# Which units below the diagonal GpSimd sums for layer b's softmax denominators, and which TensorE takes directly

### What is the reference?

```python
Q = _split_heads(x, H)
K = _split_heads(x @ Wk + bk, H)
V = _split_heads(x @ Wv + bv, H)
...
scores = jnp.einsum('bhqd,bhkd->bhqk', Q, K) + mask
attn = jax.nn.softmax(scores, axis=-1)
o = jnp.einsum('bhqk,bhkd->bhqd', attn, V)
o = o.transpose(0, 2, 1, 3).reshape(B, S, -1)
return x + jax.nn.gelu(o, approximate=False) @ Wf + bf
```

### What was edited?

In jobs 20 to 30 a unit below the diagonal was added up by GpSimd unless its number `kt` in the job left 2 when divided by 3; now it is unless `kt` leaves 3 when divided by 4. The last unit below the diagonal still goes to TensorE directly. Job 31, and the jobs of the first chunk, are as they were.

```diff
-SUMMED = [n for n, (j, kt) in enumerate(UNITS) if JOBS[j][0] == 1 and (j >= 31 or kt % 3 != 2) and kt < TPC * JOBS[j][1] - 1]
+SUMMED = [n for n, (j, kt) in enumerate(UNITS) if JOBS[j][0] == 1 and (j >= 31 or kt % 4 != 3) and kt < TPC * JOBS[j][1] - 1]
```

### What does the profiler show before the change?

One profiled execution on the slowest core, in us unless ns is written; L12 is line 12 of the kernel. 1 busy time (PEld: TensorE's weight loads), 2 busy tenths in 40 slices (PEclk: granted clock), 3 DMA queues, 4 the chain that ended last, 5 costly groups with the idle time before them and its releaser, 6 DMA issues.

```text
span 1200.4 us, 22099 instructions
## 1 busy us (share of the span) xinstructions
PE 1102.5 (92%) x7604; PEld 389.4 (32%) x7604; DVE 853.7 (71%) x2932; ACT 721.6 (60%) x1075; POOL 416.5 (35%) x417
## 2 busy tenths in 40 slices
PE   5888899998998999989899999999999999999898
PEld 2232225222243222422332235322244223422355
DVE  4888887978868987327886766877866876682722
ACT  6655674676647777675455555565555656566551
POOL 3432211410012300122323222863542947485720
PEclk9698999989999999998999999999999999999899
DMA  5415003010003100003002200040000000000000
GB/s 175 140 55 128 1 2 54 15 41 1 1 2 54 54 2 1 2 2 55 1 15 62 33 1 2 14 93 2 2 1 11 1 2 1 11 1 2 1 10 9
DMA packets 36222, 31.75 MB, mean 26 GB/s; under 512 B 4240, under 2 KB 35600, under 8 KB 36112
## 3 DMA queue, kind: packets, MB, share of 16 engines
q1 hardware_dynamic: 36112, 30.36, 10.5%
HBM read 16.33 MB, written 13.63 MB: 25 GB/s over the span
## 4 chain that ended last, share of the span: by engine, by line
PE 68%; issue 14%; DVE 9%; ACT 8%; DMA 1%; POOL 0%; DVEq 0%; SPq 0%; ACTq 0%
PE psum L841 16%; PE psum L823 13%; PE psum L949 8%; PE psum L958 8%; PE psum L800 8%; ACT probs L1060 6%; PE psum L860 6%; DVE above_out L1183 5%; DVE max_parts L1183 2%; PE psum L932 1%; PE psum L922 1%; PE psum L894 1%; PE psum L881 1%; PE psum L988 1%; PE psum L867 1%
## 5 line engine op out<-in xcount | busy, mean ns | idle before, releaser
L1183 DVE CUSTOM_DVE_ANT_0 above_out<-psum,above 128x512 bf16<-128x512 f32 (+3 forms) x1280 | 717.9, 607 | 242.7 <-PE psum L800 237.3
L1060 ACT ACTIVATE probs<-psum 128x512 f32<-128x512 f32 (+5 forms) x853 | 592.5, 716 | 434.5 <-PE psum L823 428.8
L800 PE MATMUL psum<-k_rows,q_rows 48*128 48x512 bf16 (+3 forms) x1280 | 372.6, 361 | 36.7 <-DVE max_parts L1183 28.6
L823 PE MATMUL psum<-q_rows,k_rows 51*128 51x512 bf16 (+3 forms) x1280 | 373.9, 359 | 19.8 <-ACT probs L1060 17.1
L823 PEld LDWEIGHTS psum<-q_rows,k_rows 51*128 51x128 bf16 x1280 | 96.4, 94 | 413.1 <-ACT probs L1060 233.4
L636 POOL TENSOR_SCALAR_AFFINE_SELECT probs<-probs 128x512 f32<-128x512 f32 x128 | 81.3, 635 | 358.7 <-ACT probs L1060 358.5
L651 POOL TENSOR_TENSOR k_rows<-k_rows,probs 128x2048 f32<-128x2048 f32 (+1 forms) x39 | 162.8, 4174 | 41.8 <-ACT probs L1060 38.6
L841 PE MATMUL psum<-probs,va_mem 128*32 128x512 f32 (+3 forms) x1280 | 155.9, 560 | 2.4 <-ACT sums L1067 2.4
L841 PE MATMUL psum<-probs,v_b 128*32 128x512 f32 (+3 forms) x1280 | 152.3, 548 | 1.1 <-ACT sums L1067 1.0
L800 PEld LDWEIGHTS psum<-k_rows,q_rows 48*128 48x128 bf16 x1280 | 90.9, 94 | 134.5 <-DVE max_parts L1183 113.3
L1183 DVE DVE_READ_ACCUMULATOR2_ANT max_parts<- 128x1 f32 x1280 | 105.7, 83 | 0.1
(11 more groups left out here) (94 smaller groups left out, 639.7 us busy)
## 6 DMA issues: line engine op xcount, KB each, us to landing
q_rows<-rows_b_q SPq DMA_DIRECT2D x8, 384.0 KB, 6.2
k_rows<-rows_b_k SPq DMA_DIRECT2D x8, 384.0 KB, 9.8
rows_a_q<-hidden SPq DMA_DIRECT2D x4, 384.0 KB, 2.6
rows_a_k<-hidden SPq DMA_DIRECT2D x4, 384.0 KB, 3.6
q_rows<-rows_a_q SPq DMA_DIRECT2D x16, 96.0 KB, 2.3
k_rows<-rows_a_k SPq DMA_DIRECT2D x16, 96.0 KB, 2.3
w_sb<-in_w SPq DMA_DIRECT2D x2, 768.0 KB, 5.4
q_rows<-rows_a_q SPq DMA_DIRECT2D x4, 384.0 KB, 6.6
```

What stands on the lines that cost most here:

```text
L800: nc.tensor.matmul(bank[RING_BANK[e][0]][:, 0:w], q_rows[rows, (CHUNKS * layer + c) % 2, u, i * P:(i + 1) * P], k_rows[rows, key_slot(laye ...
L823: done = nc.tensor.matmul(bank[score_bank(n, h)][:, 0:w], k_rows[rows, key_slot(layer, kt // TPC), u, kt % TPC * P:(kt % TPC + 1) * P], q_ ...
L1060: nc.scalar.activation(probs[:, n % SLOTS, first:end, 0:w], psum[:, b:b + end - first, 0:w], ACT.Exp, scale=HD ** -0.5 if JOBS[j][0] == 0 ...
L1183: nc.vector.tensor_tensor_reduce(above_out[:, FREED[e] % 2, 0:w], bank[RING_BANK[e][0]][:, 0:w], mask, 1.0, -3e38, ALU.add, ALU.max, max_p ...
```

### What were the times without the change?

| | |
|---|---|
| time, median of 3 runs | 1204.16 us (1202.82 to 1205.64) |
| the profiled execution: its time, its span | 1202.15 us, 1200.4 us |
| PE (TensorE matmul) busy | 1102.5 us, 92% |
| DVE (VectorE) busy | 853.7 us, 71% |
| ACT (ScalarE) busy | 721.6 us, 60% |
| POOL (GpSimd) busy | 416.5 us, 35% |
| L860, direct products with ones | 776 records, 84.6 us |
| L651, additions of GpSimd | 51 records, 215.0 us (162.8 and 52.2) |
| granted TensorE clock, mean | 0.968 of full speed |

### What was expected?

The prediction took TensorE to bound the kernel from layer b's second chunk on: 11.7 us saved less 6 us of waits for GpSimd leaves about 6 us, so 1198 us, range 1191.5 to 1204 us.

### Did it help?

The kernel now needs 2.4% more time.

The changed kernel took 1234.43 us, median of four runs (1228.90 to 1238.74), against 1204.45 us before (1202.82 to 1205.64): a ratio of 1.0236, 95% interval 1.0201 to 1.0272. It is 30 us slower where 6 us less were forecast. Ratios here are estimated from all runs of both kernels, so they differ a little from the quotient of the two medians (1.0249 in this case).

A forecast was written before the change was run, and what follows sets the result against it.

The forecast's parts named there:

- TensorE bounds the kernel, so eleven units taken off it are 11.7 us: From the second chunk on, TensorE sets the end; eleven head groups each lose eight matmul records, 1.06 us, 11.7 us in all.
- GpSimd has the room on average, and lacks it where a norm falls between the additions, about 6 us in three jobs: Waits of 2 to 3 us in two groups of the fourth chunk, 1 to 2 in one of the third; 6 together.
- the masks and the slots: Fourth chunk's last full group: first diagonal mask 4.5 us later; four probability slots give about two steps of patience.
- The forecast's step of 3.4 us: One step of TensorE and ScalarE, estimated at 3.4 us over some eleven steps in the fourth chunk's last full group.
- more than 1.4 us of waits in every one of eleven jobs, behind GpSimd's queue, then 1208 us: Additions of 4.54 us hold up exponentials in all eleven groups, over 1.4 us each; about 1208 us; slower had chance 0.12.

### Why was the prediction wrong?

**Main cause, missed altogether.** The sum had two terms, TensorE's time saved and waits for GpSimd's longer queue; what a GpSimd addition does to VectorE was not in it. The work comes in jobs (four heads, 512 queries), of which the change touches eleven, and it put a second GpSimd addition straight behind the first in each. The first starts when the former job's denominators are done; some 5 us later VectorE copies that job's reciprocals, 512 columns from SBUF to SBUF (L1230). In four jobs the copy now falls into the second addition and is done only when that is: 4.2 to 4.6 us instead of 0.43. TensorE then idles 2.3 to 4.0 us, and its granted clock falls: 0.87 instead of 0.96 and 1.00 in two windows of 40 us that hold such a copy. With the new rule in those four jobs alone the kernel took 1226.6 us against 1203.4 us; with it in the other seven alone, 1211.1 us; and the changed kernel with the copy read from PSUM, where an addition does not touch it, took 1217.9 us instead of 1234.4 us, while the same edit does nothing measurable to the kernel before (ratio 1.0014, 0.9979 to 1.0049).

The Trainium skill, page "SBUF — State Buffer", section "Who interferes with whom", says that VectorE and GpSimd share one pair of SBUF ports, that a copy of VectorE can claim it when it runs in a mode that uses both of its port pairs, and that whoever comes second is blocked for the whole instruction of the first. The trace agrees: the copy ended 0.3 us after the addition in each of the four jobs, and in job 29, where the copy came first by 0.03 us, the addition was the longer one, 4.79 us against 4.53. The same section lets an instruction of VectorE pass that has at most one input in SBUF and runs outside those modes. The sixteen copies with their input in PSUM, all of 0.69 us, behave like that.

**The step "TensorE bounds the kernel, so eleven units taken off it are 11.7 us": wrong.** The price of a unit was right: 88 records fewer took 11.5 us off the group. But a busy share of 93% and 95% over 60 us was read as proof that each microsecond of that engine counts. With eleven direct products left out and nothing put in their place the kernel took 1204.5 us against 1204.4 us. Most of it had only filled a wait: the next matmuls on TensorE, those for the maxima (L800), were waiting for VectorE to free their PSUM banks. In the trace without the products some 3 us came back and were lost again to the clock. The profile before showed the sign, 28.6 us and 113.3 us of idle time ahead of the matmuls and of the weight loads of L800 that VectorE ended. The two overlap, and they are taken over the whole span:

```profile
L800 PE MATMUL psum<-k_rows,q_rows 48*128 48x512 bf16 (+3 forms) x1280 | 372.6, 361 | 36.7 <-DVE max_parts L1183 28.6
...
L800 PEld LDWEIGHTS psum<-k_rows,q_rows 48*128 48x128 bf16 x1280 | 90.9, 94 | 134.5 <-DVE max_parts L1183 113.3
```

**The step "GpSimd has the room on average, and lacks it where a norm falls between the additions, about 6 us in three jobs": right in kind.** With the new rule in the seven jobs that hold those three the loss was 0.74% (0.37 to 1.12), 7.7 us between the medians, with nothing saved against it. The wait named was that for the masks and the slots; the one that shows most is the transpose of the maxima, whose parts GpSimd makes behind its additions: idle time ahead of it that GpSimd ended rose from 0.3 to 10.3 us, weight loads and matmuls counted together. (The forecast's step of 3.4 us is 3.5 by its own sum, 38.45 us over eleven steps; nothing hangs on it.)

**The rival, "more than 1.4 us of waits in every one of eleven jobs, behind GpSimd's queue, then 1208 us": wrong place.** That the kernel could come out slower was right, 1208 us was too low, and the loss is not even: four jobs hold 20.5 of the 26.9 us by which the changed trace is behind.

**The clock was not in the sum.** At a mean of 0.968 over 1200.4 us TensorE spent 77 us at the lower of its two levels, at 0.954 over 1227.0 us 113 us (twice the missing share times the span). The same product of the values took 1.94 us at the lower level (1.2 GHz) and 1.07 us at the higher (2.4 GHz), so 36 us more at the lower level cost up to 36 x (1 - 1.07 / 1.94) = 16 us, if TensorE alone set the pace. The Trainium skill, page "TensorE: Matmul & The Clock Gate", section "Terms", puts the penalty at the throttled time multiplied by the missing share of the clock; an estimate by that page would be 18 us, and where the two differ the measured product decides. The kernel before gives a second price: in its 34 runs beside the experiments the time at the lower level lay between 65 and 126 us, and the kernel's time followed it, 0.30 us for each us (from 1199.9 to 1216.7 us). An estimate from that line, for all runs and not for one trace: at the same clock the changed kernel would be 16 us slower than the kernel before, with the new rule in the four jobs alone 12 us and in the other seven 4 us. The 12 us are as much as the four gaps of TensorE behind the long copies, 4.03 + 2.68 + 2.48 + 2.29 = 11.5 us. The remaining 14 of the 30 us go with the lower clock. No run held the clock fixed.

What stays open: some 9 us of the loss (4 to 15) remain when the copies are out of the way. By the same line about 4 us of them would be left at the same clock. The traces point at GpSimd's queue in jobs 24 and 30, and its share of the chain of work that ended last is 0% in the kernel before, 4% in the changed kernel and 10% with the copies read from PSUM; no run removed the queue and kept the clock.

### What carries over to other kernels?

Before an operation is moved to GpSimd, or placed right behind another one there, list what VectorE does between SBUF tensors at that time: its short copies can become as long as GpSimd's longest instruction, and the profile books this as busy time of VectorE and not as a wait. Price work taken off the busiest engine by what its next instruction waits for, not by its busy share; leaving the work out altogether is a cheap test of the upper bound. Where an engine runs in order, a small piece of work that another engine needs (here the split of the maxima) may be better placed ahead of long additions than behind them; that was not tried here.

### What did the runs show of the hardware that was not expected?

- A copy of VectorE from SBUF to SBUF, 128x512 in f32, takes 0.43 us alone and up to 4.59 us when it begins inside a GpSimd addition; it ends 0.3 us or so after the addition. Read from PSUM it took 0.69 us in all 32 executions of two runs. The other order costs GpSimd 0.26 us (4.79 against 4.53).
- Where such a copy began 0.03 us ahead of the addition it took 0.43 us, where it began 0.2 us behind its start 4.6 us. A quarter of a microsecond in the timing of two engines thus decides whether a job pays for the change.
- A reciprocal of VectorE over 512 columns takes 3.36 us and one over 16 columns 0.25 us, so it costs some 6.3 ns a column, (3358 - 250) / 496, an estimate, against 0.69 us for a copy of the 512 from PSUM.
